# Turning normalised tiles by transposing DMAs instead of by TensorE

## The diff under test

The first half's `xn2` and the second half's `xn` and `xn2` are no longer turned by TensorE. SP issues one transposing DMA of 256 KB for each tile, from the token-major tile straight into its place in `xn` or `xn2`. Scale and offset are applied afterwards in place by ScalarE: in the first half in 16 pieces of 128 x 512 in slots 6 to 9 (four a slot), in the second in 8 pieces of 128 x 1024 in slots 0 to 7. VectorE scales the first half's attention tiles two a slot in slots 3 to 6 instead of one a slot in slots 3 to 10. The first half's `xn` is still turned by TensorE.

```diff
         def sync_program(sp):
...
+            for tt in range(NT128):
+                sp.wait_ge(ve_ln, tt + 1)
+                sp.dma_start(out=tile_cols(xn2, tt), in_=ln2_tl(tt), transpose=True).then_inc(x2f_ld[tt // 2], 16)
             for h in range(2):
...
+                def turn(tt):
+                    g = NT128 + tt
+                    if h == 0:
+                        sp.wait_ge(ve_sc, g + 1)
+                        sp.dma_start(out=tile_cols(xn, tt), in_=xn_tl(g), transpose=True).then_inc(xt_ld[tt % 2], 16)
+                        sp.wait_ge(ve_ln, g + 1)
+                        sp.dma_start(out=tile_cols(xn2, tt), in_=ln2_tl(g), transpose=True).then_inc(x2_ld[tt % 2], 16)
...
                 load_res(0)
+                turn(0)
                 next_x(2)
                 load_res(1)
+                turn(1)
                 next_x(3)
                 for c in range(N_P):
-
+                    if c == N_P - 1:
+                        turn(6)
+                        turn(7)
...
                     if c < 2:
+                        turn(2 + 2 * c)
                         next_x(4 + 2 * c)
                         load_res(c + 2)
+                        turn(3 + 2 * c)
                         next_x(5 + 2 * c)
...
         def tensor_program(pe):
...
-            def turn(h, n):
-                tt = ln_tile_at(h, n, LN_TURN)
-                if tt is not None:
-                    turn_xn(NT128 + tt)
-                    turn_x2(NT128 + tt)
...
                     u_first(h, k)
-                    if h == 0 and 0 <= k - X2_AT < NT128:
-                        turn_x2(k - X2_AT)
...
                             if j == 0:
-                                pe.wait_ge(ac_x2, NT128 * h + 4 * (ti + 1))
+                                pe.wait_ge(ac_x2, 3 * NDC if h else NDC * (ti + 1))
...
                 if h:
-                    pe.wait_ge(ve_xe, NT128)
+                    input_turned(pe, xt_ld)
...
         def vector_program(ve):
...
                 if g >= NT128 + 2:
-                    ve.wait_ge(pe_tx, g - 1)
+                    ve.wait_ge(xt_ld[g % 2], 16 * ((g - NT128) // 2))
...
                 elif g >= NT128 + 2:
-                    ve.wait_ge(pe_t2, g - 1)
+                    ve.wait_ge(x2_ld[g % 2], 16 * ((g - NT128) // 2))
...
-            def xn_back(g):
-                ve.wait_ge(pe_tx, g + 1)
-                ve.tensor_copy(tile_cols(xn, g % NT128), pT_xn[ln_bank(g)][:, :]).then_inc(ve_xe, 1)
...
-                    if h == 0 and 0 <= k - X2_AT < NT128:
-                        ln_scale2(k - X2_AT)
+                    if h == 0 and 0 <= k - X2_AT < NT128 // 2:
+                        ln_scale2(2 * (k - X2_AT))
+                        ln_scale2(2 * (k - X2_AT) + 1)
...
         def scalar_program(ac):
...
-            def xn2_back(g):
-                ac.wait_ge(pe_t2, g + 1)
-                for dc in range(NDC):
-                    t0 = dc * TH + g % NT128 * 128
-                    op = ac.activation(xn2[:, t0:t0 + 128], pT_x2[ln_bank(g)][:, dc * 128:(dc + 1) * 128],
-                                       AF.Identity, bias=bet[:, dc:dc + 1], scale=gam[:, dc:dc + 1])
-                op.then_inc(ac_x2, 1)
+            def xn2_affine(dc):
+                if dc == 0:
+                    input_turned(ac, x2_ld)
+                t = xn2[:, dc * TH:(dc + 1) * TH]
+                ac.activation(t, t, AF.Identity, bias=bet[:, dc:dc + 1], scale=gam[:, dc:dc + 1]).then_inc(ac_x2, 1)
+
+            def xn2_affine0(dc, ti):
+                for j in (2 * ti, 2 * ti + 1):
+                    ac.wait_ge(x2f_ld[j], 32)
+                t = cols(xn2, dc, ti)
+                ac.activation(t, t, AF.Identity, bias=bet[:, dc:dc + 1], scale=gam[:, dc:dc + 1]).then_inc(ac_x2, 1)
...
                 for k in range(0 if h else EARLY, SLOTS):
-                    if h == 0 and 0 <= k - X2_AT - 1 < NT128:
-                        xn2_back(k - X2_AT - 1)
+                    m = 4 * (k - X2_AT - 3)
+                    if h == 0 and 0 <= m < NDC * NTT:
+                        for dc in range(m % NDC, m % NDC + 4):
+                            xn2_affine0(dc, m // NDC)
+                    if h and k < NDC:
+                        xn2_affine(k)
```

More of the change, by code:

```diff
@@ L311 @@
         ("a", 2), ("a", 3), ("k", 2), ("k", 3), ("q", 2), ("q", 3)]
-LN_STATS, LN_SCALE, LN_TURN, LN_BACK, LN_EVERY = 1, 2, 3, 4, 3
+LN_STATS, LN_SCALE, LN_EVERY = 1, 2, 3
 CONSTS = (("ban", NIC), ("gam", NDC), ("bet", NDC), ("s1c", NHC), ("s2c", NHC), ("hs1c", NHC),
@@ L365, in build_program @@
         pe_tx = sem("pe_tx")
-        pe_t2 = sem("pe_t2")
-        ve_xe = sem("ve_xe")
+        xt_ld = sems("xt_ld", 2)
+        x2_ld = sems("x2_ld", 2)
+        x2f_ld = sems("x2f_ld", NT128 // 2)
         ac_xe = sem("ac_xe")
@@ L558, in build_program @@
         with ExitStack() as c:
-            pT_xn, pT_x2 = [], []
+            pT_xn = []
             for i in range(2):
@@ L564, in build_program @@
                 ps(f"gape{i}", [128, 512], F32, c)
-                pT_x2.append(ps(f"pT_x2{i}", [128, 1024], BF16, c))
+                ps(f"gapf{i}", [128, 512], F32, c)
         with ExitStack() as c:
@@ L584, in build_program @@
             pZ = [ps(f"pZ{i}", [128, 512], F32, c) for i in range(2)]
-            pT_xn.append(ps("pT_xn3", [128, 1024], BF16, c))
-            pT_x2.append(ps("pT_x23", [128, 1024], BF16, c))
         kr = cinv
@@ L686, in ln2_tl @@
             return xn_tile[g][:, :] if g < NT128 else ln2_tile[g % 2][:, :]
-        def ln_bank(g):
-            return g % 2 if g < NT128 else 2
         def ln_tile_at(h, n, step):
@@ L694, in ln_tile_at, with input_turned @@
             return tt if h == 0 and r == 0 and 0 <= tt < NT128 else None
+        def input_turned(eng, lds):
+            for ld in lds:
+                eng.wait_ge(ld, 16 * (NT128 // 2))
         def q_made(h):
@@ L820, in add_xn @@
                 if h:
-                    gp.wait_ge(ve_xe, NT128)
+                    input_turned(gp, xt_ld)
                 else:
@@ L938, in turn_xn @@
                 pe.wait_ge(ve_sc, g + 1)
-                if g > NT128:
-                    pe.wait_ge(ve_xe, g - NT128)
-                elif 2 <= g < NT128:
+                if g >= 2:
                     pe.wait_ge(ac_xe, g - 1)
                 for dc in range(NDC):
-                    op = pe.transpose(pT_xn[ln_bank(g)][:, dc * 128:(dc + 1) * 128],
+                    op = pe.transpose(pT_xn[g % 2][:, dc * 128:(dc + 1) * 128],
                                       xn_tl(g)[:, dc * 128:(dc + 1) * 128], ident_b[:, :])
                 op.then_inc(pe_tx, 1)
[L949 to L954, removed]
-                for dc in range(NDC):
-                    op = pe.transpose(pT_x2[ln_bank(g)][:, dc * 128:(dc + 1) * 128],
-                                      ln2_tl(g)[:, dc * 128:(dc + 1) * 128], ident_b[:, :])
-                op.then_inc(pe_t2, 1)
             def ln():
@@ L1299, in layers @@
                     product(g, X, RA11, "B11", True)
-                    turn(h, 7 * c)
                     pe.wait_ge(ve_s1, g + 1)
@@ L1303, in layers @@
                     product(g, Z, RS1, "T1", True)
-                    turn(h, 7 * c + 1)
                     pe.wait_ge(ac_sv, 3 * g + 1)
@@ L1308, in layers @@
                     product(g, X, RA11, "T2", False)
-                    turn(h, 7 * c + 2)
                     loaded(g, RA12)
@@ L1313, in layers @@
                     product(g, Y, RA12, "B21", False)
-                    turn(h, 7 * c + 3)
                     pe.wait_ge(ac_sv, 3 * g + 3)
@@ L1318, in layers @@
                     product(g, X, RA21, "T3", False)
-                    turn(h, 7 * c + 4)
                     pe.wait_ge(ve_s4, g + 1)
                     product(g, Z, RA12, "B22", False)
-                    turn(h, 7 * c + 5)
                     pe.wait_ge(ve_c, 2 * g + 1)
@@ L1326, in layers @@
                     product(g, X, RA22, "T4", False)
-                    turn(h, 7 * c + 6)
             pe.wait_ge(gp_const, 4)
@@ L1455, in x_sum @@
                         (x_block(1, 1), x_block(0, 1)), (x_block(1, 0), t[1]))[n]
+                if h and n == 0:
+                    input_turned(ve, xt_ld)
                 if n in (1, 3):
@@ L1488, in ln_ahead @@
                     ln_scale2(NT128 + tt)
-                tt = ln_tile_at(h, n, LN_BACK)
-                if tt is not None:
-                    xn_back(NT128 + tt)
             def slots(h):
                 for k in range(0 if h else EARLY, SLOTS):
-                    if h == 0 and 0 <= k - X2_AT < NT128:
-                        ln_scale2(k - X2_AT)
+                    if h == 0 and 0 <= k - X2_AT < NT128 // 2:
+                        ln_scale2(2 * (k - X2_AT))
+                        ln_scale2(2 * (k - X2_AT) + 1)
                     if k in TX_AT[h]:
@@ L2145, in xn_back0 @@
                 ac.wait_ge(pe_tx, g + 1)
```

(14 more changed lines are left out.)

## What the kernel has to compute

```python
xn = _layernorm(x)                       # per token, no scale or offset
# attention branch: a second layer norm, with gamma and beta, then projections
mu = mean(xn); var = mean((xn - mu) ** 2)
xn2 = (xn - mu) / sqrt(var + 1e-5) * gamma + beta
q, k, v, alpha = xn2 @ Wq, xn2 @ Wk, xn2 @ Wv, sigmoid(xn2 @ Wa + ba)
S_t = alpha_t * S_(t-1) + k_t v_t^T      # per head, k normalised
attn = (S_t q_t) @ Wo + xn
# feed-forward branch, on xn
h = silu(xn @ W1 * s1) * (xn @ W2 * s2)  # 1024 -> 4096
h = gelu(h @ H1 * hs1); h = gelu(h @ H2 * hs2)
out = x + attn + h @ W3 * s3
```

## Baseline

| | before |
|---|---|
| median of 3 runs | 2339.73 us (2336.99 to 2521.75) |
| profiled execution, time | 2339.16 us |
| profiled execution, span of the slowest core | 2337.3 us |
| TensorE busy | 2274.1 us, 97% |
| VectorE busy | 1405.1 us, 60% |
| ScalarE busy | 889.6 us, 38% |
| GpSimd busy | 412.1 us, 18% |
| chain of waits: TensorE / VectorE / issue / DMA | 89% / 4% / 3% / 3% |
| granted TensorE clock, slowest and fastest core | 0.998, 1.000 |
| second stage, 1095 to 1185 us: TensorE / VectorE busy | 87.97 / 57.98 us of 90 |

### Its profile

One profiled execution on the slowest core, in us unless ns is written; L12 is line 12 of the kernel. 1 busy time (PEld: TensorE's weight loads), 2 busy tenths in 40 slices (PEclk: granted clock), 3 DMA queues, 4 the chain that ended last, 5 costly groups with the idle time before them and its releaser, 6 DMA issues.

```text
span 2337.3 us, 44760 instructions; the slowest of 8 cores (2327.9 to 2337.3 us)
## 1 busy us (share of the span) xinstructions
PE 2274.1 (97%) x14398; PEld 1351.3 (58%) x14480; DVE 1405.1 (60%) x2324; ACT 889.6 (38%) x1723; POOL 412.1 (18%) x755
## 2 busy tenths in 40 slices
PE   7999999999999999999999999999999999999999
PEld 3444446666666666665444444566666666666654
DVE  5367875555667555557554788755565765555553
ACT  5787423333333333333437863233333323333310
POOL 2021321111111111110011214111111111111110
PEclk9999999999999999999999999999999999999999
DMA  7368676767675767677973568465656665756585
GB/s 155 59 89 132 111 125 79 95 89 94 89 96 80 95 89 93 86 96 142 200 124 62 95 123 150 87 99 83 100 83 99 88 91 78 104 80 103 75 155 133
DMA packets 121900, 239.95 MB, mean 103 GB/s; under 512 B 13520, under 2 KB 13648, under 8 KB 121168
## 3 DMA queue, kind: packets, MB, share of 16 engines
q0 software_dynamic: 100800, 195.08, 59.3%
q1 hardware_dynamic: 20880, 42.03, 7.4%
HBM read 415.32 MB, written 16.78 MB: 185 GB/s over the span
## 4 chain that ended last, share of the span: by engine, by line
PE 89%; DVE 4%; issue 3%; DMA 3%; ACT 1%; DVEq 0%; ACTq 0%; POOL 0%; SPq 0%; POOLq 0%
PE pZ L1265 28%; PE pX L1265 18%; PE pY L1265 16%; PE pu L1035 9%; PE pu L994 5%; PE pX L1273 4%; PE pG L1087 3%; PE pZ L1273 2%; PE pG L1096 1%; DMA w2b<-w2t 1%; DMA xin<-x 1%; PE pY L1273 1%; PE pH L1189 1%; DMA ring<-w3t 0%; PE pG L1189 0%
## 5 line engine op out<-in xcount | busy, mean ns | idle before, releaser
L1265 PE MATMUL pY<-e,aslot 128*128 128x342 bf16 x1536 | 253.9, 308 | 4.7 <-DVE e L1711 2.7
L842 POOL DMA_DIRECT2D aslot<-h2t x256 | 135.1, 528 | 621.1 <-PE pX L1265 270.1
L1265 PE MATMUL pZ<-r1q,aslot 128*128 128x342 bf16 x1536 | 239.0, 307 | 4.7 <-DVE pZ L1838 2.3
L1265 PE MATMUL pZ<-e,aslot 128*128 128x342 bf16 x1536 | 243.4, 308 | 0.0
L842 POOL DMA_DIRECT2D aslot<-h1t x256 | 135.7, 530 | 610.5 <-PE pX L1265 333.4
L1265 PE MATMUL pZ<-r0q,aslot 128*128 128x342 bf16 x1536 | 239.1, 307 | 1.9 <-DVE aslot L1755 1.1
L1265 PEld LDWEIGHTS pY<-e,aslot 128*128 128x128 bf16 x1536 | 147.8, 98 | 82.2 <-issue 11.0
L1265 PEld LDWEIGHTS pZ<-r1q,aslot 128*128 128x128 bf16 x1536 | 147.2, 97 | 82.8 <-issue 9.7
L1265 PEld LDWEIGHTS pZ<-r0q,aslot 128*128 128x128 bf16 x1536 | 147.8, 97 | 78.0 <-issue 3.7
L1265 PEld LDWEIGHTS pZ<-e,aslot 128*128 128x128 bf16 x1536 | 148.8, 98 | 74.4 <-issue 1.2
L1265 PE MATMUL pX<-r0q,aslot 128*128 128x342 bf16 x1024 | 169.6, 308 | 1.9 <-ACT s L2345 1.9
(11 more groups left out here) (231 smaller groups left out, 3684.5 us busy)
## 6 DMA issues: line engine op xcount, KB each, us to landing
aslot<-h1t POOLq DMA_DIRECT2D x256, 256.0 KB, 6.4
aslot<-h2t POOLq DMA_DIRECT2D x256, 256.0 KB, 6.3
w1b<-w1t POOLq DMA_DIRECT2D x64, 256.0 KB, 5.7
w2b<-w2t POOLq DMA_DIRECT2D x64, 256.0 KB, 6.6
ring<-w3t POOLq DMA_DIRECT2D x32, 512.0 KB, 10.0
xin<-x SPq DMA_DIRECT2D x16, 512.0 KB, 10.0
xf_t<-xf SPq DMA_DIRECT2D x32, 256.0 KB, 8.2
res<-xf_t SPq DMA_DIRECT2D x32, 256.0 KB, 6.4
```

The costliest lines, as they stand in the source:

```text
L842: gp.dma_start(out=aslot[s_][:, :], in_=layer_w[st][c + N_PAIR * (int(name[1]) - 1), :, k0:k0 + NQ, :].rearrange("p c o -> p (c o)")).then ...
L1265: op = pe.matmul(bank[:, 0:THIRD], w[:, kc * 128:(kc + 1) * 128], b[:, kc, :], start=((name == "16" or name == "8" and g in FIRST) and kc ...
```

## Forecast, written ahead of the run

The prediction took TensorE to bound the kernel everywhere, busy for 97% of the span. It summed 2339.7 - 10.8 (transposes removed) + 3 (first half) + 3 (second stage) = 2335 us, range 2326 to 2364.

## On the chip

New time over old: 1.0218, so slower.

| | before | after |
|---|---|---|
| median | 2338.7 us | 2391.7 us |
| ratio | | 1.0218, 95% interval 1.0184 to 1.0252 |
| span of the profiled execution, fastest and slowest core | 2327.9, 2337.3 us | 2347.8, 2389.9 us |
| TensorE busy, slowest core | 2274.1 us | 2273.5 us |
| mean granted clock, slowest core | 0.999 | 0.985 |

The account below looks back on a forecast made before the run.

Parts of the forecast that it names:

- Taking 24 groups of transposes off TensorE saves 10.8 us.: Both halves: 24 groups of eight transposes leave TensorE at 0.45 us each, 10.8 us, all of it on the path.
- A landing 3 to 5 us late costs the first half 2 to 4 us.: First half: ScalarE waits in program order for turned tiles ahead of the silu that frees TensorE's banks; 2 to 4 us.
- The second stage costs 2 to 4 us, as VectorE has time to spare.: Second stage: SP's transposes precede input and residual loads, delaying VectorE's statistics and the sums TensorE needs; 2 to 4 us.
- VectorE's spare 32 us: Second stage: VectorE has 32 us of 90 to spare, the reason given for a cost of only 2 to 4 us.
- The other side: Both stages: transposes at 5 us of queue each cost 22 plus 30 to 40 us, about 2385 us; over 2% slower 0.13.

## Afterwards

### Why the prediction was wrong

The prediction was 2335 us, a small gain, with a range of 2326 to 2364 us. The kernel took 2391.7 us, 2.2% more than before.

The main cause: beside GpSimd's weight loads SP gets through its transposing DMAs slowly, and what it issues behind them comes late. In the first half's last layer the sixteen transposes held SP for 64.8 to 92.5 us, depending on the core, and VectorE waited 22.5 to 54.8 us for input tiles, TensorE behind it. With the sixteen weight loads of that stage cut to a sixteenth of their bytes (which leaves most of the layer's weights out), all 24 transposes in place, the sixteen held SP for 23 to 26 us, each landed in about 4 us, and the kernel took the time of the kernel before (ratio 1.0006, 0.9994 to 1.0018). With the full weight loads but plain copies of the same 24 x 256 KB in 1 KB pieces, which turn nothing, it took that time as well (0.9999, 0.9986 to 1.0013), the sixteen copies holding SP for 10 to 13 us. So for this stage, which holds 38 of the 51 us, neither the bytes nor the transposing alone is the cause: only both together lose the time. Small pieces are a part of it, as plain copies in pieces of 256 bytes lost 18 us beside the same loads.

The landing time does not show this. Beside the full weight loads the transposes of that stage landed in 7.6 to 14.3 us and the 1 KB copies, which cost nothing, in 7.5 to 13.8 us (medians of the cores).

Point by point:

- *Taking 24 groups of transposes off TensorE saves 10.8 us.* The groups went, and with the weight loads cut the second stage gained about 8 us (some 4 to 13), near the 7.2 of its 16 groups. In the changed kernel, the products after five long waits ran at down to half speed and took 10.7 us more, so TensorE's busy time was 2273.5 us after 2274.1.
- *A landing 3 to 5 us late costs the first half 2 to 4 us.* The step was right in its mechanism, ScalarE waiting in program order ahead of the silu, and mis-sized: on the slowest core the transposes landed 10.9 us after their issue (median), ScalarE waited 13.4 and 8.4 us, and TensorE 15.7 us; on the other cores TensorE waited 6.0 to 11.6 us. With the first half's transposes alone the kernel was 10 us slower than before (ratio 1.0041), net of the 3.6 us saved.
- *The second stage costs 2 to 4 us, as VectorE has time to spare.* This is the step that failed: it put the transposing itself at nothing and counted only a later place in SP's program. VectorE waited 49.1 us for input tiles on the slowest core, and TensorE behind it and at the start of the second half 18.5 + 11.8 + 10.0 + 2.4 = 42.7 us. With the second half's transposes alone the kernel was 38 us slower (ratio 1.0161). VectorE's spare 32 us did not help, because one late tile held it for up to 20.7 us at a stretch. Order was not it: with the input loads issued by ScalarE the kernel took 2402.9 us, and VectorE waited 60.3 us for the transposes' own buffers instead.
- *The other side: 5 us of the queue for each transpose, 22 us lost in the first half, 30 to 40 more in the second stage, about 2385 us; slower by over 2% had a chance of 0.13.* It is near what happened: on the slowest core SP was held 4.2 us for each in the first half (33.3 us for eight) and 5.4 us for each in the second stage. It put too much on the first half (measured 10 us net) and about the right amount on the second (38 us net). No row of the kernel before priced a transposing DMA, and both halves of the change rested on one; that uncertainty asked for a wider range.

By the differences between the runs, an estimate of the 51 us is: -10.8 us of transposes off TensorE; +10.6 us for bytes, order and in-order waits (plain 1 KB pieces end at the old time); +18 us for pieces of 256 bytes instead of 1 KB (ratio 1.0076); +33 us for transposing those pieces beside the weight loads.

The Trainium skill, on the page "Advanced Engine Details and Errata" under "X-Bar Transpose (TRN2)", says that on TRN2 a transposing DMA is as fast as a regular one. The runs agree where the weight loads were cut: 3.5 and 4.1 us to landing, and 5.1 us for a plain load of as many bytes. Beside the full weight loads they do not: in the first half the packets of a transpose took 1.4 to 3.0 us of all sixteen engines, by core, against 1.2 us for a plain copy of the same bytes in about as many packets, and the kernel took 2391.7 us against 2357.3. Here the measurement decides.

The first half's weight loads were never cut, so that its 10 us have the same cause is argued, not shown; plain 1 KB copies cost TensorE at most 3.7 us of waits there, the transposes 6.0 to 15.7.

What stays open: what it is in the weight loads that hinders the transposes, and what SP waits for while one holds it. Cutting the loads took away their bytes, the reads from HBM and their conversion from float32 together, and added 27.8 us of clearing by GpSimd. The kernel before was not run with the loads cut; TensorE waited 4.3 us for VectorE's sums in its first half's last layer and 1.6 us in that of the kernel with them cut, so up to some 3 us of the second stage's 8 may be theirs. Whether the transposes slow the weight loads in turn is clear on three cores only (16.2 to 19.2 us to landing; 10.9 to 11.8 us on the other five, 9.8 to 11.7 before). That something inside the engines is shared is inferred from these times and the shares; no run separates it.

### What to carry to other kernels

Price a transposing DMA under the traffic that it will meet, not by its bytes, and by how long it holds its issuer as well as by its landing: the same 256 KB held SP for some 1.5 us beside few weight bytes and 4.1 to 5.8 us beside full weight loads, while plain 1 KB copies that landed just as late held it for 0.7 us and cost nothing. Before moving work off a bound engine, compare the few microseconds it holds there (here 0.45 us a group, 0.46% of the time for all) with what a late landing does through engines that run in program order. When a load looks late, look for what its issuer was held by, and test whether moving the load helps before believing in the order of the queue.

### What was not expected of the hardware

- A transposing DMA of 256 KB (1056 packets under 512 bytes) held the issuing SP for 1.2 us at the least and, beside weight loads with the input loads issued by ScalarE, for up to 25.9 us.
- The cores run the same program on the same amount of data, and yet the loss by core ranged from 10.5 us (core 6, 2337.3 to 2347.8) to 56.4 us (core 3, 2327.9 to 2384.3) in the profiled executions. It is not the core that decides: core 6, the least slowed there, was the slowest of another execution (2390.4 us).
- After a wait of TensorE the granted clock was low for the next products. Windows view, slowest core: stretch, its length, busy time (and count) of TensorE, its weight loads, VectorE, ScalarE and GpSimd, granted clock, DMA share, GB/s. The first row is a stretch at full work, the second the middle of a wait:

```profile
1120.00:1137.00 17.00, 16.95 (x79) 7.65 (x79) 9.92 (x13) 2.85 (x8) 1.61 (x4) 1.00 1.22 134
1144.00:1157.00 13.00, 0.00 (x0) 0.00 (x0) 0.00 (x0) 0.00 (x0) 0.00 (x0) 0.55 1.37 193
```

The clock of the waiting stretch is 0.55, near the lower of the two levels (1.2 of 2.4 GHz), and the product after it took 6.21 us for 3.62. TensorE, VectorE, ScalarE and GpSimd all stood still for those 13 us, while one transpose held SP for 12.14 us.
